# Loads, first layer norm and decay tables of a hybrid block: one block with the norm on rows as loaded, products on VectorE and decays stored once

### What does this kernel compute?

```python
x = x + delta_attention(layernorm(x))      # the change acts in and ahead of this one
x = x + mixture(layernorm(x))
x = x + decay_attention(layernorm(x))
x = x + mixture(layernorm(x))

def layernorm(x, eps=1e-5): return (x - mean(x)) / sqrt(var(x) + eps)

def delta_attention(x):
    q, k, v = silu(conv4(x @ Wq)), silu(conv4(x @ Wk)), silu(conv4(x @ Wv))    # k, v: 3 per token
    beta = 2 * sigmoid(x @ Wb)
    g = -exp(A_log) * softplus(x @ Wa + dt_bias)                               # a log decay per token, head
    q, k = l2norm(q) * d ** -0.5, l2norm(k)
    for each token, per sequence and head:
        S = S * exp(g)
        for i in range(3): S = S + beta_i * outer(k_i, v_i - k_i @ S)
        o = q @ S
    return (rmsnorm(o) * rms_weight * silu(x @ Wg)) @ Wo
```

### Which lines change?

The three blocks of the prologue become one. Mean and variance are taken of the rows as loaded, on 128 tokens by 128 features, and both the rows and the normed rows are turned by TensorE. The table products are all on VectorE (half were on GpSimd), the softplus series is in a form with fewer operations, and `edec` is stored once, in a layout where a span's four sequences lie together; `dec_load` reads each row three times. A store now moves 32 partitions x 1024 columns in pieces of 64 columns (256 bytes). The stores are all issued by SyncE, and are waited for in `dec_load` by a semaphore per head, no longer at the end of the block. Weights and taps of head 0 are fetched in the prologue. Some memsets go from VectorE to GpSimd.

```diff
...
-def decay_tables(nc, g):
...
+def prologue(nc, g, fetch):
+
+    NC = T // TC
+    QB = NTOK // 128 // B
     with ExitStack() as ctx:
         new_sem = semaphores(nc, ctx)
...
+            src = d["x"].rearrange("b t d -> (b t) d").rearrange("(j p) d -> p j d", p=128)
+            sp.dma_start(g.ident[:, :], d["c_ident"]).then_inc(ld_id, 16)
+            for q in range(B):
+                sp.dma_start(blocks(xin, q), blocks(src, q)).then_inc(ld_x[q], 16)
+            sp.dma_start(wba[:, 0:NHH * NH], d["Wb"]).then_inc(w_in, 16)
+            sp.dma_start(wba[:, NHH * NH:32], d["Wa"]).then_inc(w_in, 16)
+            sp.dma_start(small[:, 0, :], d["dt_bias"].partition_broadcast(128)).then_inc(w_in, 16)
+            sp.dma_start(small[:, 1, :], d["A_log"].partition_broadcast(128)).then_inc(w_in, 16)
+            sp.dma_start(upto4[:, :], d["c_upto4"]).then_inc(w_in, 16)
+            sp.dma_start(upto_bd[:, :], d["c_upto_bd"]).then_inc(w_in, 16)
+            sp.dma_start(after_bd[:, :], d["c_after_bd"]).then_inc(w_in, 16)
+            fetch(sp)
+            sp.dma_start(g.mean[:, :], d["c_mean"]).then_inc(cst, 16)
+            sp.dma_start(g.centre[:, :], d["c_centre"]).then_inc(cst, 16)
+            sp.dma_start(g.pick[:, :, :], d["c_pick"]).then_inc(cst, 16)
+            sp.dma_start(g.rms_in[:, :], d["rms_weight"].unsqueeze(1)).then_inc(cst, 16)
             sp.wait_ge(b2_ev, 1)
...
-                sp.dma_start(g.gdec_d[h].rearrange("b (c t) -> c b t", t=TC), gx[32 * (h % 4):32 * (h % 4) + 32, h // 4, :].rearrange("c (b t) -> c b t", b=B)).then_inc(t_out, 16)
+                sp.dma_start(g.gdec_d[h].rearrange("b (c t) -> c b t", t=TC), gx[32 * (h % 4):32 * (h % 4) + 32, h // 4, :].rearrange("c (b t) -> c b t", b=B)).then_inc(g.gdec_out, 16)
             for h in range(NH):
                 sp.wait_ge(mask_ev, h + 1)
...
+                for b in range(B):
+                    sp.dma_start(g.edec_d[h, :, :, b, :], ex[TC * b:TC * (b + 1), h, :].rearrange("t (s x) -> t s x", x=SPAN)).then_inc(g.edec_out[h], 16)
+            sp.wait_ge(g.gdec_out, 16 * NH)
+            sp.wait_ge(cst, 16 * 4)
             sp.wait_ge(b_in, 16)
...
+            def turn(dst, src, q, sem):
+                for a in range(2):
+                    for k in range(4):
+                        last = nc.tensor.transpose(dst[:, a, 128 * k:128 * k + 128], src[:, QB * q + 4 * a + k, :], g.ident[:, :])
+                    last.then_inc(sem, 1)
+
+            def raw(q):
+                pe.wait_ge(ld_x[q], 16)
+                need(pe, x_ev, 2 * q - 1)
+                turn(RAW, xin, q, raw_mm)
+
+            def hat(q):
+                pe.wait_ge(hat_ev, q + 1)
+                need(pe, xn_ev, 2 * q - 1)
+                turn(HAT, xh, q, hat_mm)
+
+            def gates(q):
+                pe.wait_ge(xn_ev, 2 * q + 2)
+                for c in range(NC):
+                    last = nc.tensor.matmul(GA[TC * q:TC * (q + 1), c, :], g.xn[:, q, PAD + TC * c:PAD + TC * (c + 1)], wba[:, :], start=True, stop=True)
+                last.then_inc(ga_mm, 1)
+
+            pe.wait_ge(ld_id, 16)
+            raw(0)
+            raw(1)
+            hat(0)
+            raw(2)
             pe.wait_ge(w_in, 16 * 7)
...
+            hat(1)
+            gates(0)
+            raw(3)
+            hat(2)
+            gates(1)
+            hat(3)
+            gates(2)
+            gates(3)
...
-            act.wait_ge(chain, 1)
-            nc.scalar.activation(bsig[:, :, :].rearrange("p e c -> p c e"), GA[:, :, 0:NHH * NH], ACT.Sigmoid).then_inc(sig_ev, 1)
+            def keep_x(q):
+                for a in range(2):
+                    act.wait_ge(raw_mm, 2 * q + a + 1)
+                    nc.scalar.activation(g.xT[:, q, TILE * a:TILE * (a + 1)], RAW[:, a, :], ACT.Copy).then_inc(x_ev, 1)
+
+            def square(q):
+                act.wait_ge(cent_ev, q + 1)
+                for j in range(QB * q, QB * (q + 1)):
+                    last = nc.scalar.activation(sq[:, j, :], xh[:, j, :], ACT.Square, accum_out=var[:, j:j + 1])
+                last.then_inc(sq_ev, 1)
+
+            def keep_xn(q):
+                for a in range(2):
+                    act.wait_ge(hat_mm, 2 * q + a + 1)
+                    nc.scalar.activation(g.xn[:, q, PAD + TILE * a:PAD + TILE * (a + 1)], HAT[:, a, :], ACT.Copy).then_inc(xn_ev, 1)
+
+            for q in range(B):
+                keep_x(q)
+                square(q)
+                if q:
+                    keep_xn(q - 1)
+            keep_xn(B - 1)
+            act.wait_ge(min_ev, 1)
+            nc.scalar.activation(e[:, :, :], e[:, :, :], ACT.Exp).then_inc(e_ev, 1)
             act.wait_ge(w_in, 16 * 7)
             nc.scalar.activation(small[:, 2, :], small[:, 1, :], ACT.Exp).then_inc(al_ev, 1)
-            act.wait_ge(chain, 2)
-            nc.scalar.activation(e[:, :, :], e[:, :, :], ACT.Exp).then_inc(ex_sp, 1)
+            act.wait_ge(al_ev, 1)
+            nc.scalar.activation(small[:, 2, :], small[:, 2, :], ACT.Copy, scale=-1.0).then_inc(nal_ev, 1)
+            act.wait_ge(z_ev, 1)
+            nc.scalar.activation(bsig[:, :, :].rearrange("p e c -> p c e"), GA[:, :, 0:NHH * NH], ACT.Sigmoid).then_inc(sig_ev, 1)
+            act.wait_ge(sig_ev, 1)
+            nc.scalar.activation(bsig[:, :, :], bsig[:, :, :], ACT.Copy, scale=2.0).then_inc(b2_ev, 1)
             act.wait_ge(gd_mm, 1)
             nc.scalar.activation(gx[:, :, :], GD[:, :, :], ACT.Exp).then_inc(gx_ev, 1)
             for h in range(NH):
...
+                act.wait_ge(ge_mm, h + 1)
+                nc.scalar.activation(ex[:, h, :], GE[h % 2][:, :, :].rearrange("p a x -> p (a x)"), ACT.Exp).then_inc(ex_ev, 1)
 
         @block.gpsimd
         def _(pool):
...
+            nc.gpsimd.memset(mhalf[:, :], -0.5)
+            nc.gpsimd.memset(g.xn[:, :, 0:PAD], 0.0)
+            nc.gpsimd.memset(g.half[:, :], 0.5)
+            nc.gpsimd.memset(g.minus_half[:, :], -0.5).then_inc(preset, 1)
+            pool.wait_ge(preset, 1)
+            for q in range(B):
+                pool.wait_ge(ve_ev, q + 1)
+                c = slice(QB * q, QB * (q + 1))
+                nc.gpsimd.tensor_tensor(rs[:, c], var[:, c], mhalf[:, :], ALU.pow).then_inc(rs_ev, 1)
...
+            c = lambda q: slice(QB * q, QB * (q + 1))
+            wide = lambda t, q: t[:, c(q)].unsqueeze(2).broadcast_to([128, QB, D])
+
+            def total(q):
+                dve.wait_ge(ld_x[q], 16)
+                nc.vector.tensor_reduce(nm[:, c(q)], blocks(xin, q), AX.X, ALU.add).then_inc(sum_ev, 1)
+
+            def mean(q):
+                dve.wait_ge(sum_ev, q + 1)
+                nc.vector.tensor_scalar(nm[:, c(q)], nm[:, c(q)], -1.0 / D, None, ALU.mult).then_inc(nm_ev, 1)
+
+            def centre(q):
+                dve.wait_ge(nm_ev, q + 1)
+                nc.vector.tensor_tensor(blocks(xh, q), blocks(xin, q), wide(nm, q), ALU.add).then_inc(cent_ev, 1)
+
+            def var_eps(q):
+                dve.wait_ge(sq_ev, q + 1)
+                nc.vector.tensor_scalar(var[:, c(q)], var[:, c(q)], 1.0 / D, 1e-5, ALU.mult, ALU.add).then_inc(ve_ev, 1)
+
+            def norm(q):
+                dve.wait_ge(rs_ev, q + 1)
+                nc.vector.tensor_tensor(blocks(xh, q), blocks(xh, q), wide(rs, q), ALU.mult).then_inc(hat_ev, 1)
+
+            total(0)
+            mean(0)
+            centre(0)
+            for q in range(1, B):
+                total(q)
+                mean(q)
+                var_eps(q - 1)
+                centre(q)
+                norm(q - 1)
+            var_eps(B - 1)
+            norm(B - 1)
...
+            nc.vector.tensor_tensor(z[:, :, :], GA[:, :, NHH * NH:32].rearrange("p c h -> p h c"), bias, ALU.add).then_inc(z_ev, 1)
+            dve.wait_ge(z_ev, 1)
+            nc.vector.scalar_tensor_tensor(e[:, :, :], z[:, :, :], -1.0, z[:, :, :], ALU.mult, ALU.min).then_inc(min_ev, 1)
+            dve.wait_ge(e_ev, 1)
+            nc.vector.tensor_scalar(s[:, :, :], e[:, :, :], 2.0, None, ALU.add).then_inc(se_ev, 1)
+            dve.wait_ge(se_ev, 1)
+            nc.vector.reciprocal(s[:, :, :], s[:, :, :]).then_inc(inv_ev, 1)
+            dve.wait_ge(inv_ev, 1)
+            nc.vector.tensor_tensor(s[:, :, :], s[:, :, :], e[:, :, :], ALU.mult).then_inc(s_ev, 1)
+            dve.wait_ge(s_ev, 1)
+            nc.vector.tensor_tensor(s2[:, :, :], s[:, :, :], s[:, :, :], ALU.mult).then_inc(s2_ev, 1)
+            dve.wait_ge(s2_ev, 1)
+            nc.vector.tensor_scalar(p[:, :, :], s2[:, :, :], 2.0 / 17, None, ALU.mult).then_inc(p_ev, 1)
+            terms = (15, 13, 11, 9, 7, 5, 3)
+            for k, n in enumerate(terms):
+                dve.wait_ge(p_ev, k + 1)
+                nc.vector.scalar_tensor_tensor(p[:, :, :], p[:, :, :], 2.0 / n, s2[:, :, :], ALU.add, ALU.mult).then_inc(p_ev, 1)
+            dve.wait_ge(p_ev, len(terms) + 1)
+            nc.vector.scalar_tensor_tensor(p[:, :, :], p[:, :, :], 2.0, s[:, :, :], ALU.add, ALU.mult).then_inc(p_ev, 1)
```

(157 more changed lines are left out.)

4 lines of the change are left out of this document (removed).

### What does the profiler show before the change?

The page is one execution under the profiler, slowest core; times in us unless marked ns, Lnnn a source line. Parts: engine busy times, 40 slices in busy tenths (PEclk is TensorE's granted clock), DMA queues, the critical chain, the costliest instruction groups (busy, mean ns, idle before and its releaser), DMA issues. The chain is left out here.

```text
span 3326.9 us, 87187 instructions
## 1 busy us (share of the span) xinstructions
PE 3061.8 (92%) x29132; PEld 2374.8 (71%) x29132; DVE 2511.3 (75%) x5790; ACT 2269.4 (68%) x6807; POOL 1958.8 (59%) x3085
## 2 busy tenths in 40 slices
PE   4367999999999999999999999999988999848998
PEld 3146888888888888888888888888875444545443
DVE  2467999999999999999999999999754444564443
ACT  2267888888888888888888888888643333323333
POOL 0268888888888888888888888888731000000000
PEclk8678999999999999999999999999998999959999
DMA  1646777777777777777677777677532332002323
GB/s 45 176 137 167 177 177 172 175 182 183 175 181 167 180 183 177 183 177 178 173 181 183 172 177 179 170 188 181 137 91 56 142 143 96 9 4 74 143 96 121
DMA packets 612613, 491.36 MB, mean 148 GB/s; under 512 B 498396, under 2 KB 525692, under 8 KB 606028
## 3 DMA queue, kind: packets, MB, share of 16 engines
q1 hardware_dynamic: 609868, 479.51, 56.0%
q10 hardware_dynamic: 2304, 6.29, 0.7%
HBM read 285.40 MB, written 200.25 MB: 146 GB/s over the span
## 5 line engine op out<-in xcount | busy, mean ns | idle before, releaser
L965 DVE SCALAR_TENSOR_TENSOR conv_k<-PP,tk,conv_k 128x256 f32<-128x256 f32 x1536 | 723.4, 479 | 62.3 <-ACT conv_k L800 33.7
L741 POOL TENSOR_TENSOR X<-X,tmp 96x31 f32<-96x31 f32 (+15 forms) x992 | 535.4, 540 | 77.8
L965 DVE SCALAR_TENSOR_TENSOR conv_v<-PP,tv,conv_v 128x256 f32<-128x256 f32 x1152 | 539.2, 477 | 45.5 <-ACT conv_v L800 35.7
L738 POOL TENSOR_TENSOR tmp<-At,X 96x31 f32<-96x31 f32 (+15 forms) x992 | 488.3, 492 | 64.9 <-DMA At<-n_d 6.7
L1138 PE MATMUL PP<-xn,wk 128*128 128x268 f32 x1024 | 343.4, 419 | 71.2 <-DMA tk<-in_conv_q_dram 40.9
L724 POOL TENSOR_TENSOR rk<-ss,half 96x8 f32<-96x8 f32 x128 | 209.3, 1635 | 172.6 <-DVE ss L933 172.6
L800 ACT ACTIVATE conv_k<-PP,tk 128x256 f32<-128x256 f32 x512 | 245.8, 482 | 91.0 <-PE PP L1138 84.3
L706 POOL TENSOR_TENSOR Sg<-S,gend 128x512 f32<-128x512 f32 x256 | 266.6, 1042 | 61.5 <-DVE S L924 61.4
L772 ACT ACTIVATE recA<-TG,es 96x128 f32<-96x128 f32 x1024 | 285.8, 369 | 6.5 <-DVE es L958 6.5
L1102 PE MATMUL RB<-rhs,Yf 96*96 96x128 f32 x2048 | 270.0, 275 | 15.4 <-DVE rhs L913 15.4
L764 ACT ACTIVATE recA<-TG 128x128 f32<-128x128 f32 x1024 | 266.4, 273 | 24.8 <-PE TG L1189 24.8
(11 more groups left out here) (282 smaller groups left out, 6771.6 us busy)
## 6 DMA issues: line engine op xcount, KB each, us to landing
kqg_d<-kqgA SPq DMA_DIRECT2D x128, 512.0 KB, 6.3
kqgB<-kqg_d SPq DMA_DIRECT2D x128, 512.0 KB, 4.6
rec_d<-recA SPq DMA_DIRECT2D x128, 480.0 KB, 3.3
recB<-rec_d SPq DMA_DIRECT2D x128, 480.0 KB, 5.9
f1gates<-f1gates_d SPq DMA_DIRECT2D x24, 1024.0 KB, 6.7
f2gates<-f2gates_d SPq DMA_DIRECT2D x24, 1024.0 KB, 6.8
gdec<-gdec_d SPq DMA_DIRECT2D x128, 128.0 KB, 5.8
apk_d<-apkA SPq DMA_DIRECT2D x128, 128.0 KB, 3.4
```

Source lines behind the costliest of these rows:

```text
L738: nc.gpsimd.tensor_tensor(t, At[q % 2][:, j, j + 1:].unsqueeze(2).broadcast_to(sh), X[q % 2][:, j, 0:cols].unsqueeze(1).broadcast_to(sh), ...
L741: nc.gpsimd.tensor_tensor(x, x, t, ALU.subtract).then_inc(sub_ev, 1)
L965: return nc.vector.scalar_tensor_tensor(acc, src[:, :, j:j + SPAN], w[:, j:j + 1], acc, ALU.mult, ALU.add)
```

### How fast was the old version?

| what | value |
|---|---|
| median of three runs | 3327.58 us |
| profiled execution, time and span | 3328.68 us, 3326.9 us |
| TensorE (PE) busy, share of the span | 3061.8 us, 92% |
| VectorE (DVE) | 2511.3 us, 75% |
| ScalarE (ACT) | 2269.4 us, 68% |
| GpSimd (POOL) | 1958.8 us, 59% |
| mean granted TensorE clock | 0.955 |
| start of the first gate projections, z of all sequences there | 56.2 us, 61.5 us |
| first projection of the recurrence | 140.6 us |
| TensorE busy in 140 to 300 us | 96.4 us |

### Did it help?

Run time went down by 1.9%.

The kernel after takes 3263.74 us (median of 4 runs, 3257.61 to 3265.66) against 3326.31 us for the kernel before in the same runs (3323.03 to 3331.83): a ratio of 0.9813, 95% interval 0.9801 to 0.9825, or 62.6 us less. The profiled execution took 3265.66 us, span 3263.9 us.

The account below looks back on a forecast made before the run. TensorE was taken to bound the recurrence, so only its start counted: z at 40 us, decays 50, last mask 72, issuing done 78 to 95, start about 83, 57 us early. Forecast 3270 us, 3256 to 3290 with 8 in 10.

Parts of the forecast that it names:

- The frame: Whole kernel: TensorE bounds the recurrence, so only the first projection's start counts; some 57 us early there reach the end.
- the 83 us: End of the prologue: the recurrence starts at about 83 us, not 140.59, some 57 us early.
- The norm: Prologue: ScalarE sets the pace, 6.5 us per 1024 tokens, 26 us for four; z at about 40 us, 61.5 before.
- The tail behind the last squares: End of the norm: root, scale, transposes, copies and gates take about 7 us.
- The softplus chain: From z to the decays: about 4.5 us of 14 saved, decays there at about 50 us, not 75.14.
- The tables: Masks on VectorE: sixteen products of 1.23 us, first matmul and exp, about 22 us; last mask near 72 us, not 102.
- The stores: Decay stores: 4.2 MB, not 12.6, in 16,384 pieces of 256 bytes; 39 us, from 56 to at most 95 us.
- 38 ns a piece: Decay stores: the queue's mean time per piece, taken for the 256-byte pieces, giving 39 us of sixteen engines.
- The slower end: Decay stores: 154 ns a piece, stores last 158 us, kernel about 3390 us; any slower result was given 0.02.
- the bounds of 78 and 95 us: Decay stores: the issuing ends between 78 and 95 us.
- the early weights: Start of the recurrence: weights, before fetched behind the stores while TensorE idled 40.92 us, are already there; no separate size.

### Why the prediction held, and where its steps were off

**The frame held.** It said that nothing but the start of the recurrence matters, since TensorE is full from then on, and put that start at 83 us, 57 us early, and the time at 3270 us. Measured: 80.48 us, 60.1 us early, and 3263.74 us. But the 83 us were not the end of a sum, as the part on the stores says. From there to the end it is 3186.3 us before and 3183.4 after; the remaining 2.9 us are less than the 8 us by which the runs of the kernel after differ, and their cause stays open.

**The main cause of the 62.6 us is a prologue shorter by 60.1 us.** It has two halves. The first head's decays are ready for storing 27.4 us earlier (the product with the triangle that masks them is done at 57.02 instead of 84.47 us); and from there to the last store issued it takes 22.1 us instead of 48.9, the rest to the first projection 1.4 instead of 7.2. The stores were tried both ways: stored once in the kernel before, with its end wait and late weights kept, they brought 20.1 us; stored three times in the kernel after, with its semaphore per head kept, they cost 35.2 us. Of the 26.8 us gained while storing, 19.7 came with storing once alone; the other 7.1 go with SyncE issuing all stores, where half of them had waited for ScalarE to finish its exps (read from the timelines, not tried by itself).

**The norm: right sum, wrong terms, by luck.** z, the gate projections with their bias, was foretold at about 40 us and came at 40.26. But ScalarE was to set the pace with 0.29 + 0.22 us a square, 6.5 us for 1024 tokens. The squares start 0.29 us apart, since the accumulator read of 0.19 us runs beside the next one: eight take 2.35 us, not 4.1. The second and third quarters were held instead by VectorE, which waits for GpSimd's root of 2.5 us and then does the last product, a new quarter every 5.4 us; the fourth came 6.8 us behind the third, since ScalarE first stood idle for 2.97 us until TensorE had turned its rows, behind 3.05 us of gate matmuls. The tail behind the last squares was put at 7 us and took 10.8 (29.5 to 40.3 us), with 5.55 us of it in the last 128 gate matmuls. So the rows came 1.2 us sooner than foretold, the four quarters took 23.7 us instead of 26, and the tail 3.8 more: three misses that cancelled. The gate matmuls are a price that the prediction did not see. Before, they took the four sequences in turn, and all 256 took 5.1 us, at a granted clock of 0.50; now they go sequence by sequence, and the last 128 alone took 5.55 us at 0.68. That the order is the reason was not tried. With the old order of loads and their waits put back, z came 6.3 us later; the other 14.9 us of the 21.2 belong to the norm's form and the merged blocks together.

**The softplus chain.** Forecast 4.5 us shorter; z to the decays went from 13.65 to 8.87 us, 4.8 shorter.

**The tables: too short, and not on the path.** They were to take 22 us from the decays to the last head's mask and took 26.2 (49.55 to 75.77), no less than the 26.5 before. Sixteen products of 1.22 us are 19.5 us, but VectorE also waited 7.5 us for exps, which the sum gave only to the first head. It cost nothing, because SyncE, once it had the first head, never waited for a mask again, and its stores ran on to 79.1 us. The margin is small: a head's mask came every 2.68 us, four stores took 2.76. With the first product of each head put back on GpSimd the last mask ended at 76.1 us and the recurrence still started 2.6 us later: the first store left 1.5 us later, and the rest is in the issuing, 23.2 against 22.1 us.

**The stores: the piece was mis-sized, and the issuing had no term.** At 38 ns a piece they were to last 39 us, to at most 95 us. That 38 ns was a mean over a stretch with pieces of all sizes. The DMA view of the kernel after, from 56 to 84 us, where nearly all are 256-byte pieces:

```profile
q1 hardware_dynamic: 17298, 4.37, 79.7%
```

0.797 x 16 x 28 / 17,298 = 20.6 ns, so 16,384 of them are 21 us of sixteen engines. The slower end that it took for the likeliest, 154 ns a piece and 3390 us, was as far off as 20.6 ns is from 154. The start foretold, 83 us, was put between the bounds of 78 and 95 us for the end of the issuing and not added up; with the 39 us and the 1.4 us measured behind the last store it would have been about 96 us. That the start came only 2.5 us before 83 us is luck in part.

The sum priced the transfers alone. But a store of 256-byte pieces also holds the engine that issues it: 0.60 us in the median in the kernel before with the decays stored once, where SyncE issued two per head and the DMA engines were 40% busy, and 0.64 us here. Thirty-two of them, 0.69 us apart, are the 22.05 us measured. Issuing and transfers thus need nearly the same time, and no run tells which of the two set it.

The pieces do cost bandwidth; windows of the kernel before and after, over their stores (stretch, length, busy time of each engine, granted clock, DMA share, GB/s):

```profile
84.50:133.40 48.90, 11.01 (x23) 3.58 (x21) 16.04 (x7) 7.01 (x14) 13.13 (x5) 0.69 0.89 250
```

```profile
57.00:79.10 22.10, 11.90 (x24) 4.06 (x24) 15.14 (x14) 6.93 (x7) 0.00 (x0) 0.92 0.91 176
```

Rows of 4096 bytes went out at 250 GB/s, pieces of 256 at 176, both with the DMA engines some 90% busy. The Trainium skill, page "DMA: Bandwidth & Descriptors", section Specifications, gives 512 bytes as the least transfer for line rate. By that rule the new layout pays for its pieces, and these windows agree: engines as busy as before moved 176 instead of 250 GB/s, and a third of the bytes took 45% of the time, 22.1 of 48.9 us.

**What the waits and the early weights gave.** The prediction counted the early weights as there and said nothing of the waits; neither had a price of its own. With a wait for all stores put back at the end of the prologue the recurrence started 2.2 us later, with the weights of head 0 fetched late 3.95 us later. Together that is 6.2 us, nearly the 5.9 us by which the last store and the first projection moved together.

### What carries over to other kernels?

When a pipeline behind a prologue is full, find the moment at which its first instruction starts and price a change by that moment alone: 60.1 us there were 62.6 us at the end. Copies that a load could make from one stored row (reading it three times) should not be written out; look at what the last store waits for, not at the last computation. A semaphore per head hides only what is in flight when the issuing ends (2.2 us here), so it gives little when the engine that issues the stores must be through with all of them before the next stage; fewer stores and fewer bytes help there, and here both fell to a third together. Price a store by both: the time that it holds the issuing engine, and the time of its transfer.

### What did the runs show of the hardware?

- A store costs the engine that issues it, and more in small pieces. With the DMA engines 40% busy, SyncE took 0.60 us in the median for a 128 KB store in 256-byte pieces (the kernel before, decays stored once). In 4096-byte rows it took 0.42 us with the DMA engines 85% busy (the kernel before, up to 99 us), and a small constant 0.43 us.
- With the DMA engines some 90% busy, two engines that issue at once hold each other back. Where SyncE and ScalarE issued stores in 4096-byte rows at the same time, one took ScalarE 1.00 us in the median, not the 0.45 us of ScalarE alone, and the two together moved no more, 252 GB/s against 255. In the kernel before, ScalarE's issues beside SyncE's, then alone:

```profile
L355 ACTq DMA_DIRECT2D edec_d<-ex x17: 450/996/1278, 100.1 to 116.9; - x17
L355 ACTq DMA_DIRECT2D edec_d<-ex x30: 434/448/1218, 117.7 to 132.9; - x30
```

- Little is in flight when the issuing ends: with a wait for all stores added, the recurrence started 2.2 us later.
- VectorE and GpSimd slow each other on products with both inputs in SBUF. The same 128x1024 mask took 1.22 us with GpSimd idle and 2.38 us in the mean beside GpSimd's product; that took 2.52 us, against 1.89 us with VectorE idle. The Trainium skill, page "SBUF — State Buffer", section "Who interferes with whom", says that a VectorE instruction with two SBUF inputs contends with a GpSimd instruction that reads SBUF. These rows agree: one engine with both products kept the last mask at 75.8 us where two had it at 76.1.
- A square with an accumulator read takes ScalarE 0.29 us at 128x128 in a row of such squares, not the 0.48 us of its two rows added: in the row list of a timeline, compare starts before adding lengths.
